# Expert stages with tiles of 128 rows in place of 256

### Which function is being tuned?

```python
def ffn(x):                       # x: layernorm of the residual, 4096 rows of 128
    red = x @ w_red
    wg_n = wg / jnp.maximum(jnp.linalg.norm(wg, axis=1, keepdims=True), 0.0001)
    gates = jax.nn.softmax(red @ wg_n.T, axis=1)          # 8 experts
    idx = jnp.argmax(gates, axis=1)                       # one expert a row
    scores = jnp.take_along_axis(gates, idx[:, None], axis=1)
    h = gelu(x @ w1[e] + b1[e])                           # 128 -> 512
    y = h @ w2[e] + b2[e]                                 # 512 -> 128, e = idx of the row
    return y * scores
```

### Which lines change?

ST goes from 256 to 128. What is worked out from it moves along: NS from 24 tiles to 40, the rounds NR from 6 to 10, SPAN from 1024 rows to 512, and NC2, the blocks of 128 rows in a tile, from 2 to 1. The scratch has 5120 rows in place of 6144 and is blanked by 20 DMAs of half the size in place of 12.

```diff
 E, F, GD = 8, 512, 16
 NF = F // P
-ST = 256
+ST = 128
 SLOTS = 4
 NS = -(-((B * T + E * (ST - 1)) // ST) // SLOTS) * SLOTS
 NR = NS // SLOTS
 SPAN = SLOTS * ST
 NC2 = ST // P
```

### Where does the old version spend its time?

The page is one execution under the profiler, slowest core; times in us unless marked ns, Lnnn a source line. Parts: engine busy times, 40 slices in busy tenths (PEclk is TensorE's granted clock), DMA queues, the critical chain, the costliest instruction groups (busy, mean ns, idle before and its releaser), DMA issues. The chain is left out here.

```text
span 1227.2 us, 25954 instructions
## 1 busy us (share of the span) xinstructions
PE 857.1 (70%) x9215; PEld 597.5 (49%) x9215; DVE 732.5 (60%) x1572; ACT 534.5 (44%) x1192; POOL 529.8 (43%) x603
## 2 busy tenths in 40 slices
PE   4788878987896501999286899666766675019992
PEld 2355555555554201777132686245655561007772
DVE  6566677777657610222540799999999997202223
ACT  4567677777855200444054400255555522005441
POOL 3355555664754054344300000077777820543442
PEclk9988999999968755999688899978898797559996
DMA  6142144124210513676339400000020110126665
GB/s 180 48 139 85 64 146 140 60 95 146 98 50 4 207 37 88 178 189 180 95 108 254 85 1 1 0 1 0 0 68 0 34 35 1 34 83 181 181 181 166
DMA packets 134915, 111.75 MB, mean 91 GB/s; under 512 B 27248, under 2 KB 120368, under 8 KB 134384
## 3 DMA queue, kind: packets, MB, share of 16 engines
q1 hardware_dynamic: 129264, 99.66, 27.5%
q0 software_dynamic: 5120, 10.53, 2.5%
q10 hardware_dynamic: 432, 0.20, 0.1%
HBM read 64.80 MB, written 45.43 MB: 90 GB/s over the span
## 5 line engine op out<-in xcount | busy, mean ns | idle before, releaser
L663 DVE TENSOR_SCALAR a_mag<-a_pS 128x1024 int32<-128x1024 int32 (+1 forms) x192 | 178.0, 947 | 75.7 <-PE a_pS L866 64.0
L440 ACT ACTIVATE a_pw<-a_mag,a_eps_a 128x1024 f32<-128x1024 f32 (+1 forms) x192 | 172.8, 931 | 59.3 <-DVE a_mag L663 56.8
L325 POOL TENSOR_TENSOR a_pw<-a_pw,a_decay 128x256 f32<-128x256 f32 x128 | 93.1, 729 | 138.4 <-ACT a_pw L440 137.8
L1160 POOL DMA_INDIRECT ys_dram<-f_yo,f_who x96 | 91.9, 957 | 140.9 <-DVE f_yo L1360 124.2
L1348 DVE TENSOR_SCALAR f_ysT<-f_bY,f_b2s 128x256 f32<-128x256 f32 x48 | 23.2, 484 | 176.2 <-PE f_bY L1448 135.9
L866 PE MATMUL a_pS<-a_qf,a_kf 64*64 64x192 bf16 (+3 forms) x1536 | 107.3, 263 | 22.5 <-DVE a_mag L663 21.8
L1707 POOL TENSOR_TENSOR d_pb_p<-d_Q,d_s_sb 128x512 f32<-128x512 f32 x32 | 37.4, 1168 | 196.6 <-ACT d_s_sb L1807 196.6
L2180 PE MATMUL d_c<-d_pb_p,d_ident 128*128 128x256 f32 x256 | 73.6, 458 | 45.2 <-POOL d_pb_p L1713 45.2
L1203 ACT ACTIVATE f_hs<-f_bH,f_b1s 128x256 f32<-128x256 f32 x192 | 75.4, 475 | 67.2 <-PE f_bH L1438 39.0
L1152 POOL DMA_INDIRECT xs_dram<-f_xa,f_pos x64 | 61.6, 962 | 94.0 <-DVE f_pos L1333 75.1
L1428 PE MATMUL f_bA<-ident,f_xs 128*128 128x128 f32 x96 | 21.9, 313 | 114.0 <-DMA f_xs<-xs_dram 63.4
(11 more groups left out here) (348 smaller groups left out, 1806.1 us busy)
## 6 DMA issues: line engine op xcount, KB each, us to landing
parts_scratch<-a_parts SPq DMA_DIRECT2D x32, 384.0 KB, 3.3
f_w1s<-in_L_ffn_w_dram SPq DMA_DIRECT2D x48, 256.0 KB
f_w2s<-in_L_ffn_w_dram SPq DMA_DIRECT2D x48, 256.0 KB
a_kf<-parts_scratch SPq DMA_DIRECT2D x16, 512.0 KB, 5.1
a_qf<-parts_scratch SPq DMA_DIRECT2D x16, 512.0 KB, 6.1
xs_dram<-blank SPq DMA_DIRECT2D x12, 516.0 KB, 5.3
f_xs<-xs_dram SPq DMA_DIRECT2D x48, 129.0 KB
parts_scratch<-a_parts SPq DMA_DIRECT2D x16, 256.0 KB, 2.5
```

What stands on the lines that cost most here:

```text
L325: pool.tensor_tensor(own, own, decay[:, k, m, hf:NP:2, :], ALU.mult)\
L440: act.activation(pw[:, n % 4, 0:N], mag[:, n % 3, 0:N], ACT.Square, bias=eps_a[:, 0:1])\
L663: dve.tensor_scalar(mag[:, n % 3, 0:2 * N].bitcast(I32).rearrange("p (l t) -> p l t", l=2), pS[:, 2 * (n % 2):2 * (n % 2) + 2, 0:N].bitcas ...
L1160: pool.indirect_dma_start(ys_dram[f][:, :], bass.IndirectOffsetOnAxis(ap=who[:, q, a:a + 1], axis=0), yo[:, q, a, :], None).then_inc(ys_ou ...
```

### How fast was the old version?

| | before |
|---|---|
| time, median of three | 1233.94 us |
| profiled execution: its own time | 1229.48 us |
| its span | 1227.2 us |
| TensorE matmul busy | 857.1 us (70%) |
| VectorE busy | 732.5 us (60%) |
| ScalarE busy | 534.5 us (44%) |
| GpSimd busy | 529.8 us (43%) |
| DMA packets, bytes | 134915, 111.75 MB |
| stretch 1140 to 1180 us, in the second expert loop | PE busy 37.73 us of 40, DMA share 0.66 |

### Faster or slower?

Run time went up by 7.6%.

| | before | after |
|---|---|---|
| time, median | 1235.78 us (10 runs) | 1326.93 us (10 runs) |
| ratio, 95% interval | | 1.0763 [1.0716, 1.0809] |
| span of the profiled execution | 1227.2 us | 1336.8 us |
| first load to last load, first stage | 96.4 us, 23 steps of 4.19 | 148.4 us, 39 steps of 3.81 |
| first load to last load, second stage | 97.5 us, 23 steps of 4.24 | 150.4 us, 39 steps of 3.86 |

A forecast was written before the change was run, and what follows sets the result against it. SyncE's load issue was to bound the expert stages after the change. Each stage gains 53 us in steps and loses about 5 in its tail, 48 us; two add 96 to 1234, giving 1330 us, range 1295 to 1362.

The forecast's parts named there:

- The limit moves from TensorE to SyncE's queue: Expert stages: TensorE limits before, SyncE's load issue after, with 40 times five loads a stage in place of 24 times five.
- Before, TensorE held the step at 4.06 us almost without a gap, with SyncE close behind: Expert stages before: TensorE's 256-row tiles follow every 4.06 us; SyncE's tiles stand 3.60 us apart ahead of the loop.
- TensorE's share falls to 2.2 to 3.1 us, as the weight loads don't shrink: Expert stages after: TensorE's time per tile falls to 2.2 to 3.1 us; matmul columns halve, weight loads do not.
- 39 steps of 3.85 us, 150 us: Second stage, first to last load: 39 steps of 3.85 us make 150 us, 53 us more than before.
- The floor of 3.6 us: Expert loops after: SyncE's tile-to-tile step is at least 3.6 us, and at most 4.24.
- The way to a faster kernel, 1215 us: Expert stages: SyncE's issue takes only some 2.3 us a tile, forty tiles 92 us; faster by over 1% had chance 0.05.
- The tail shrinks by 5 us: Stage end, last load's issue to last turn back: 13.3 us before, about 5 us less after.
- The DMA engines stay below full: Expert stages: weights' traffic grows by two thirds, yet DMA engines, about 0.7 busy before, stay below full.
- Routing and blanking move by a microsecond or two: Routing ahead of the loop and blanking of the scratch stay the same but for a microsecond or two.

### Why was the prediction right, and which of its sizes were off?

Main cause: after the change the expert loops run at the pace at which SyncE issues loads, which goes by the tile. A step below is the time from one tile's first load to the next tile's. A tile of 128 rows costs SyncE the same five issues and the same register work, 3.81 and 3.86 us in the two stages, as one of 256 rows, and there are 40 in place of 24. Leaving out the two bias loads, 2.5 KB a tile, took 67 of the 91 us back; one more load of 512 bytes a tile made each step 0.62 us longer; halving the bytes of the weights changed nothing (1331 us, beside 1327), and almost a microsecond more of TensorE work a tile added 0.05 to 0.07 us to the step.

- *The limit moves from TensorE to SyncE's queue.* Right for after: in both loops SyncE waits for no other engine, the steps repeat to a few hundredths, and TensorE waits over a microsecond a tile for rows whose load was issued late. Moving two of the five issues to ScalarE's queue, with bytes and packets unchanged, gave 1282.6 us. The Trainium skill, page "DMA: Bandwidth & Descriptors", section "Issuing engines are not separate DMA queues", says that issuing from several engines saves only the time of issue, "which is usually small relative to the DMA itself". The trace agrees with the first half: the kernel moved the same 125.46 MB in the same packets, and only the issues were elsewhere. Here the small part was the limit, and the move was worth 44 us.
- *Before, TensorE held the step at 4.06 us almost without a gap, with SyncE close behind.* Misread and mis-sized. The last tiles ran so, but of the eleven that start between 1151 and 1196 us in the second stage seven began with TensorE waiting 0.2 to 0.5 us for their rows, as here (timeline of the kernel before):

```profile
1156.31 0.43 PE L1428 MATMUL f_bA<-ident,f_xs 128*128 128x128 f32 x2 [0.51 <-DMA f_xs<-xs_dram]
```

  Without the bias loads the kernel of 256 rows ran at 3.9 us a tile and took 1220.7 us, 14 less. So TensorE's own pace was 3.9 us, and 0.3 us of each step of 4.2 went away with two of SyncE's issues. SyncE's own pace of 3.8 us, seen after the change, and TensorE's of 3.9, tied together by four buffers, made steps of 4.2; how they hold each other up was not tried. It hardly moved the sum, since that took the step of before from the measured first and last load.
- *TensorE's share falls to 2.2 to 3.1 us, as the weight loads don't shrink.* At the low end: about 2.2 us. The eight passes of four matmuls over 128 columns take 1.06 us, 0.13 each, against 1.89 for 256 columns. The Trainium skill, page "TensorE: Matmul & The Clock Gate", section "LDWEIGHTS (loading the stationary operand)", puts a weight load at its columns divided by 1.2 in ns, an estimate of 107 ns for 128. The records here are longer: 137 ns at the shortest in the expert loops, and 185 for w1 and w2. They overlap the passes: eight of these loads and eight passes begin within 0.93 us, against 1.73 with 256 columns. So the loads hid behind the halved matmuls nearly as well as behind the long ones.
- *39 steps of 3.85 us, 150 us.* Right: 148.4 and 150.4 us. The floor of 3.6 us had been read from the first of three steps ahead of the loop, 3.60, 3.49 and 3.49 us; after the change they are 3.4 to 3.7 there, mostly 3.65 to 3.9 in the loop, and 4.0 to 4.1 at every fourth, where the loop closes. The way to a faster kernel, 1215 us, rested on a SyncE that needs only 2.3 us a tile: its five issues alone take 2.75 us.
- *The tail shrinks by 5 us.* Right in sum: from 18.5 to 13.3 us in each stage, from the last load's issue up to the reading back, which is what counts. Up to the last turn back, where the prediction had measured 13.3 us, it shrank to 9.5 in the second stage, by 3.8; the other 1.4 or so came behind it.
- *The DMA engines stay below full.* Right: a share of 0.65 in the loop, and 0.40 with half the bytes, with the kernel's time unchanged.
- *Routing and blanking move by a microsecond or two.* Right as far as it can be seen: 1.6 us between and behind the stages; ahead of the first one the attention's own spread, 13.7 us in the profiled executions, covers it.

Without the bias loads the kernel of 128 rows runs at 2.9 us a tile, where its issue would allow about 2.6, an estimate from 3.8 less two times 0.6. Its trace shows the rest: SyncE there waits 14.3 us in one stage and 17.5 in the other for VectorE to release a buffer of rows, 0.4 us a step. So the limit behind SyncE's issue is the release of the four buffers; a kernel with more of them was not tried.

### What carries over to other kernels?

Count the issues of the queue that feeds a loop as you count an engine's work: in one trip, from one first load to the next, times the number of trips. A smaller tile halves what goes by rows and nothing that goes by tiles; if the queue's cost per tile is already near the engine's, more tiles are slower in proportion. Before changing the size, take loads off the queue: issue some from another engine's queue (44 us here), or fold the small ones into a large one, which was not tried here. Then look again at what the queue waits for: with fewer issues it was the release of the buffers.

### What was not expected of the hardware?

A load's issue on SyncE's queue after the change takes 0.33 to 0.54 us by its record and 0.5 to 0.65 us to the next one, and a load of 512 bytes takes no less of it than one of 256 KB. Between the last issue of a tile and the first of the next another 0.9 to 1.3 us pass, a quarter to a third of the step; by the code that is where the expert's number is read and the addresses are worked out. And with TensorE busy 62% of the time the granted clock stayed at 1.00 in the stretch 560 to 600 us, the level of 2.4 GHz; two short falls in the second stage (to 0.71 in 1192 to 1202 us and 0.67 in 1222 to 1232), where eight passes took 2.07 us in place of some 1.1, left SyncE's steps at 3.7 to 4.1 us.
